# Thirty-two-column products throughout the second attention of a two-layer decoder block on one NeuronCore

## The chip, the cores and the metric

One NeuronCore of a Trainium2 chip runs the whole kernel in one launch. The metric is device time in microseconds, from the first to the last instruction with what lies around the launch; lower is better. The engines are TensorE (PE, with its weight loads shown as PEld), VectorE (DVE), ScalarE (ACT), GpSimd (POOL) and SyncE (SP), which here issues DMAs.

## What is computed

The input x has 4 batches of 256 tokens of 256 features. Two layers follow, each attention and then a feed-forward part, all with a residual. The change touches only the second layer's attention and the feed-forward work done beside it, so the rest is cut here:

```python
x = x + L0_xattn(layernorm(x), ctx, seg_id, ...)     # first attention, 128 keys
x = x + L0_ffn(layernorm(x), ...)                    # experts, top 2 of 8
x = x + L1_xattn(layernorm(x), ctx, ...)             # 1601 keys, 16 heads of 16 features
x = x + L1_ffn(layernorm(x), ...)

def L1_xattn(x, cond, wq, bq, wkv, bkv, wp, bp):
    q = qdq(x) @ qdq(wq).T + bq                      # qdq: int8 fake quantisation
    k, v = split(cond @ wkv.T + bkv)
    attn = softmax(einsum('bnhd,bmhd->bhnm', q, k) / sqrt(16))
    o = einsum('bhnm,bmhd->bnhd', attn, v)
    return qdq(o) @ qdq(wp).T + bp

def L1_ffn(x, W_up, W_down, W_gate, W_expert):
    shared = relu(x @ W_up.T) @ W_down.T
    rw = softmax(top_k(x @ W_gate.T, 2))
    return shared + sum(rw) * (x @ W_expert)
```

## The kernel before

The second attention is cut into 16 quads (`QUADS`): for each batch four quads of four heads. A quad walks over 13 key tiles (`KT`) of 128 keys, the last of 65, so there are 208 steps. The loop at L1533 writes PE's order out by hand. In each step it issues:

- `scores` (L1383, matmul at L1400) for four heads in two halves of two heads: keys as weights (99 rows, 128 columns, bf16), 256 queries as moving data, into banks 2 and 3. Before each half it waits until ScalarE has taken that bank in the step before (`ex_rdy`). ScalarE turns each half into exponentials (L1812).
- `weigh` (L1405, matmul at L1419) for the step before: the values and a column of ones as weights, fp32, 17 columns for each head, the exponentials as moving data. The four heads go to partitions 0, 32, 64 and 96 of bank 6, so each takes a strip of 32 columns of the array.
- what `schedule()` (L102) puts beside the step: chunks of the next quad's score maxima (`max_scores`, L1302, matmul at L1320), two banks of 400 or 401 keys at a time with 128 queries as weights. VectorE reduces both banks at once (L2146) and PE may be two such pairs ahead (`mx_rdy`, L1315). Sixteen of them make up a quad's maxima; they are spread by `pace` between the other products, and end before step 11.
- the other work, all through bank 7: keys of the stages to come (`keys`, L1114, fp32), values of the next batch (`values`, L1123, fp32), the query projection (`turn_xq`, `project_q`, `turn_q`, L1266 to L1292), the turned output of the last quad (`turn_out`, L1424, in step 2), the tail of the last batch with its projection and feed-forward part (`tail`, L1432), and in step 11 the `shift` (L1373, transposes at L1379), which waits for the maxima of the next quad in VectorE's form (`nst`, L2149 to L2157).

Every fp32 matmul of the code appears as two records in the trace.

The keys of a stage leave PE through ScalarE (L1647, L1648), are cut into three bf16 parts by GpSimd (L882), are written to `kscr` in DRAM by SP (L655) and read back stacked, head by head, for each quad (L665). `max_scores` waits for them before a quad's first chunk (L1307).

A matmul that writes 32 rows of a bank uses 32 columns of the array. `QUARTERED` (L74) names three quads, 1, 14 and 15, in which scores (L1397) and the maxima issued in them (L1542) are cut into four such matmuls already; `width` is passed to `max_scores` and to the loop at L1398. All other products have the full width of 128.

Of the kernel before, what the change touches and what calls it, by code (L numbers as in the profile page):

```python
# [70 lines left out]
SORTED = [2 * (b - a) + E - 1 for a, b in GROUPS]  # L71
SFIRST = [0, SORTED[0]]
QUARTER = P // 4
QUARTERED = (1, 14, 15)  # L74
NSORT = sum(SORTED)
PAIRED = [(g, at, min(2, SORTED[g] - at)) for g in range(2) for at in range(0, SORTED[g], 2)]
PAIRS = len(PAIRED)
# [145 lines left out]
def program(nc, x_in, ctx_in, ctx0_in, seg_in, ident_in, tabs_in, kk_in, ones_in, wkvc_in, wkr_in, wkrs_in,  # L223
# [3 lines left out]
    with ExitStack() as ctx:  # L227
# [709 lines left out]
        def _(pe):  # L937
# [173 lines left out]
            far_ids(pe, found, general_tensor)  # L1111


            def keys(s, c, bnk, between=None):  # L1114
                a, n = CH[c]
                for k in range(FC):
                    if k >= 1 and between:
                        between(4 * n)
                    last = mm(bank(bnk)[:, 0:n], wkvT[:, k, (s % 2) * P:(s % 2 + 1) * P], ctxT[:, k, a:a + n],  # L1119
                              start=k == 0, stop=k == FC - 1)  # L1120
                last.then_inc(k_mm, 1)

            def values(b, j, bnk, between=None):  # L1123
                for i in range(2 * j, min(2 * j + 2, KT)):
                    n = P if i < KT - 1 else KLAST
                    for k in range(FC):
                        if i % 2 + k >= 1 and between:
                            between(4 * D)
                        last = mm(bank(bnk)[0:n, (i % 2) * D:(i % 2 + 1) * D], ctxT[:, k, i * P:i * P + n],  # L1129
                                  wkvT[:, k, D:2 * D], start=k == 0, stop=k == FC - 1)  # L1130
                last.then_inc(v_mm, 1)

            NV = (KT + 1) // 2
# [132 lines left out]
            def turn_xq(b):  # L1266
                bank7(xqT_ev, b + 1)
                pe.wait_ge(xq_rdy, b + 1)
                for i in range(2):
                    for c in range(FC):  # L1270
                        at = (i * FC + c) * P
                        last = nc.tensor.transpose(bank(7).bitcast(BF16)[:, at:at + P], xq[i][:, c * P:(c + 1) * P],
                                                   identb[:, :])
                last.then_inc(xqT_mm, 1)

            def project_q(b):
                bank7(q1_rdy, b + 1)
                pe.wait_ge(xqT_ev, b + 1)
                for i in range(2):
                    for k in range(FC):  # L1280
                        last = mm(bank(7)[:, i * D:(i + 1) * D], xqT2[:, i, k, :], wintT[:, 0, k, :], start=k == 0,
                                  stop=k == FC - 1)
                last.then_inc(q1_mm, 1)

            def turn_q(b):
# [97 lines left out]
            def scores(quad, kt, first):  # L1383
                i, b, s = KT * quad + kt, quad // 4, quad // 2
                n = P if kt < KT - 1 else KLAST
                if first == 0:
                    if kt == 0:
                        pe.wait_ge(sh_rdy, quad + 1)
                    if i == 0:
                        pe.wait_ge(ld_ffn, 80)  # L1390
                    if i == 1:
                        pe.wait_ge(v_ev, 2 * NV)
                if i >= 1:
                    pe.wait_ge(ex_rdy, 2 * i - 1 + first // 2)
                for k in (first, first + 1):
                    h = 4 * (quad % 4) + k
                    width = QUARTER if quad in QUARTERED else P  # L1397
                    for r in range(0, n, width):  # L1398
                        z = min(r + width, n)
                        last = mm(bank(2 + first // 2)[r:z, (k - first) * LQ:(k - first + 1) * LQ],  # L1400
                                  kst[0:SROWS + 3, s % 2, h % HALF, kt * P + r:kt * P + z],
                                  qst[0:SROWS + 3, h, b * LQ:(b + 1) * LQ], start=True, stop=True)
                last.then_inc(sc_mm, 1)
# [28 lines left out]
            def tail(b, part, between):  # L1432

                tiles = range(2)
                at = tail_bank(b, part)
                take = bank7 if b + 1 < B else (lambda reader, value: None)
                if b + 1 == B and part in ("turn_o", "turn_x"):

                    for _ in range({"turn_o": 10, "turn_x": 17}[part]):
                        mm(bank(4), wintT[:, 1, 0, 0:P], wintT[:, 1].rearrange("p c n -> p (c n)"), start=True,  # L1440
                           stop=True)
                if part == "turn_o":
                    bank7(oiT_ev, b + 1)
                    pe.wait_ge(oi_rdy, b + 1)
                    for i in tiles:
                        for c in range(FC):
                            at = (i * FC + c) * P
                            last = nc.tensor.transpose(bank(7).bitcast(BF16)[:, at:at + P],
                                                       xq[i][:, c * P:(c + 1) * P], identb[:, :])
                    last.then_inc(oiT_mm, 1)  # L1450
                elif part == "project":
                    bank7(wp_ev, b + 1)
                    pe.wait_ge(oiT_ev, b + 1)
                    for i in tiles:
                        for k in range(FC):
                            last = mm(bank(7)[:, i * D:(i + 1) * D], xqT2[:, i, k, :], wintT[:, 1, k, :],
                                      start=k == 0, stop=k == FC - 1)
                    last.then_inc(wp_mm, 1)
                elif part == "turn_x":
                    take(x3T_ev, b + 1)  # L1460
# [7 lines left out]
                elif part == "up":  # L1468
                    take(up_rdy, b + 1)
                    pe.wait_ge(x3T_ev, b + 1)  # L1470
                    if b == 0:
                        pe.wait_ge(ld_ffn1, 64)
                    for f in range(FC):
                        for k in range(FC):
                            if f + k >= 1:
                                between(4 * D)
                            last = mm(bank(at)[:, f * 2 * P:(f + 1) * 2 * P], wup[:, k, f * P:(f + 1) * P],
                                      hT2[:, :, k, :], start=k == 0, stop=k == FC - 1)
                    last.then_inc(up_mm, 1)
                elif part == "gate":  # L1480
                    take(lg1_rdy, b + 1)
                    for i in tiles:
                        for k in range(FC):
                            last = mm(bank(at)[:, i * E:(i + 1) * E], hT[i][:, k, :], wg[:, k, :], start=k == 0,
                                      stop=k == FC - 1)
                    last.then_inc(rt_mm, 1)
                elif part == "down":
                    take(d_rdy, b + 1)
                    pe.wait_ge(up_rdy, b + 1)
                    for i in tiles:  # L1490
                        for k in range(FC):
                            if i + k >= 1:
                                between(4 * D)
                            last = mm(bank(at)[:, i * D:(i + 1) * D], upT[:, k, i * P:(i + 1) * P], wdn[:, k, :],
                                      start=k == 0, stop=k == FC - 1)
                    last.then_inc(d_mm, 1)
                elif part == "expert":
                    take(y_rdy, 2 * b + 2)
                    for i in tiles:
                        for k in range(FC):  # L1500
                            if i + k >= 1:
                                between(4 * D)
                            last = mm(bank(at)[:, i * D:(i + 1) * D], hT[i][:, k, :], wex[:, k, :], start=k == 0,
                                      stop=k == FC - 1)
                    last.then_inc(y_mm, 1)

            def beside(jobs, between):
                for what, *a in jobs:
                    if what == "shift":
                        shift(*a)  # L1510
                    elif what == "k":
                        s, c = a
                        bank7(k_ev, len(CH) * s + c + 1)
                        if c == 0:
                            pe.wait_ge(ld_ctx, 16 * (s // 2 + 1))
                        keys(s, c, 7, between)
                    elif what == "v":
                        b, j = a
                        bank7(v_ev, NV * b + j + 1)
                        if j == 0:  # L1520
                            pe.wait_ge(ld_ctx, 16 * (b + 1))
                        values(b, j, 7, between)
                    elif what == "out":
                        turn_out(*a)
                    elif what == "tail":
                        tail(*a, between)
                    elif what == "query":
                        query(*a)
# [4 lines left out]
            for quad in range(QUADS + 2):  # L1533
                for kt in range(KT):
# [4 lines left out]
                    total, count = step_work(others), len(maxima)  # L1539
                    passed = [0]  # L1540

                    width = QUARTER if quad in QUARTERED else P  # L1542
                    def pace(columns):

                        passed[0] += columns
                        while maxima and (count - len(maxima)) * total < count * passed[0]:
                            max_scores(*maxima.pop(0)[1:], width)

                    if quad < QUADS:
                        pace(1)  # L1550
# [8 lines left out]
                        weigh(STEPS - 1)  # L1559
                    beside(others, pace)  # L1560
                    while maxima:
                        max_scores(*maxima.pop(0)[1:], width)


        @block.scalar
# [796 lines left out]
```

## Time and profile before

| | us |
|---|---|
| median of 3 runs | 770.42 |
| lowest, highest | 765.66, 775.78 |
| profiled execution | 769.1 |
| its span, first to last instruction | 767.3 |
| span up to the first quad | 308.7 |
| the sixteen quads | 435.7 |
| what follows them | 22.9 |

The span is what the profile shows instruction by instruction; the time of an execution has 1.8 us more around it. Busy times add up the modelled lengths of instructions without counting overlap twice. A matmul's length holds the pipeline that it fills and drains, so neighbours overlap, and distances from start to start tell more than lengths.

### The profile page before, as it was taken

The page shows a single profiled execution, that of the slowest core. Times are in us where ns is not written, and L with a number is a line of the kernel's source. Part 1 is how long each engine was busy: PE and PEld are TensorE (multiplying, and loading weights), DVE is VectorE, ACT ScalarE, POOL GpSimd, SP SyncE. Part 2 cuts the span into 40 slices and gives each one's busy share as a digit, 9 for nine tenths or more (in the row PEclk, how much of TensorE's full clock was granted, in tenths as well). Part 3 has the DMA queues.
Part 4 walks back from the last instruction along what each step waited for, and adds up shares of the span by engine and source line. Part 5 has one row for each costly group of instructions (what it writes and reads, how often), then busy time and mean ns, then how long its engine had stood idle before and what let it go on. Part 6 is the DMA issues. An engine that isn't in the chain of part 4 may idle for free.

```text
span 767.3 us, 14381 instructions
## 1 busy us (share of the span) xinstructions
PE 717.5 (94%) x5640; PEld 419.3 (55%) x5640; DVE 519.8 (68%) x960; ACT 398.3 (52%) x740; POOL 217.3 (28%) x212
## 2 busy tenths in 40 slices
PE   7999999988989899989998999999999999999996
PEld 4445767765868774444444455543546554445534
DVE  4977989553653428778786777776676667687714
ACT  2100443545544541667665665566574666574870
POOL 2398313131473135407025050015023004100000
PEclk9999999999999999999998999999999999799999
DMA  9900000204277878915944917402964600730000
GB/s 303 361 0 1 1 2 1 86 0 180 84 260 243 175 150 143 139 34 110 126 107 113 130 15 152 57 1 107 157 79 109 100 1 1 148 47 15 3 2 15
DMA packets 40365, 72.05 MB, mean 94 GB/s; under 512 B 6308, under 2 KB 27684, under 8 KB 39397
## 3 DMA queue, kind: packets, MB, share of 16 engines
q1 hardware_dynamic: 37416, 60.39, 36.6%
q0 software_dynamic: 2736, 9.07, 4.9%
q10 hardware_dynamic: 144, 1.64, 0.7%
q8 instruction: 47, 0.77, 0.5%
q14 instruction: 22, 0.18, 0.1%
HBM read 48.66 MB, written 22.42 MB: 93 GB/s over the span
## 4 chain that ended last, share of the span: by engine, by line
PE 57%; DVE 20%; issue 12%; ACT 4%; POOL 4%; DMA 3%; SPq 0%; POOLq 0%; DVEq 0%; ACTq 0%
PE ps L1419 10%; PE ps L1320 9%; PE ps L1400 8%; PE ps L1129 6%; PE ps L1119 5%; DVE small L2146 4%; POOL r L801 2%; PE ps L1043 2%; PE ps L1086 2%; PE ps L1229 2%; PE ps L1074 2%; DVE small L1952 1%; DVE r L1920 1%; DMA r<-xscr 1%; DVE r L1927 1%
## 5 line engine op out<-in xcount | busy, mean ns | idle before, releaser
L2146 DVE TENSOR_REDUCE small<-ps 128x2 f32<-128x800 f32 (+3 forms) x272 | 252.3, 940 | 96.3 <-PE ps L1320 94.8
L1812 ACT ACTIVATE r<-ps 128x512 f32<-128x512 f32 (+1 forms) x416 | 225.7, 596 | 77.5 <-PE ps L1400 75.1
L1320 PE MATMUL ps<-r 96*128 96x401 bf16 (+3 forms) x686 | 136.5, 340 | 3.3 <-DMA r<-qscr 1.2
L1400 PE MATMUL ps<-r 99*128 99x256 bf16 (+3 forms) x1288 | 134.9, 276 | 3.2 <-ACT r L1812 1.4
L1419 PE MATMUL ps<-r 128*17 128x256 f32 (+1 forms) x1664 | 133.1, 392 | 0.3 <-ACT r L1812 0.3
L1400 PEld LDWEIGHTS ps<-r 99*128 99x128 bf16 (+3 forms) x1288 | 78.4, 98 | 54.5 <-ACT r L1812 19.6
L882 POOL TENSOR_TENSOR r<-r 128x401 bf16<-128x401 f32 (+3 forms) x72 | 66.4, 954 | 91.1 <-ACT r L1648 90.1
L1320 PEld LDWEIGHTS ps<-r 96*128 96x128 bf16 (+1 forms) x686 | 42.1, 98 | 77.2 <-issue 38.5
L1129 PE MATMUL ps<-wkvT,r 128*128 128x256 f32 (+1 forms) x208 | 58.2, 406 | 1.1 <-ACT r L1659 0.8
L1119 PE MATMUL ps<-r,wkvT 128*128 128x400 f32 (+1 forms) x128 | 53.6, 523 | 1.2 <-DVE x L1958 0.8
L1419 PEld LDWEIGHTS ps<-r 128*17 128x17 f32 (+1 forms) x1664 | 31.2, 96 | 38.7 <-issue 37.0
L921 POOL TENSOR_TENSOR small<-small 128x2 f32<-128x2 f32 x4 | 2.8, 697 | 167.3 <-DVE small L2235 167.3
L810 POOL TENSOR_TENSOR r<-r,small 128x1024 f32<-128x1024 f32 x16 | 30.1, 1899 | 67.3 <-DVE small L1953 67.3
L1129 PEld LDWEIGHTS ps<-wkvT,r 128*128 128x128 f32 (+1 forms) x208 | 38.4, 196 | 15.4 <-issue 6.1
L801 POOL TENSOR_TENSOR r<-r 64x512 f32<-64x512 f32 x32 | 40.4, 1264 | 13.5 <-DVE r L1927 11.0
L1625 ACT ACTIVATE r<-r 128x1024 f32<-128x1024 f32 x16 | 16.1, 1048 | 48.9 <-DVE r L1943 48.9
L1659 ACT ACTIVATE r<-ps 128x512 f32<-128x512 f32 (+1 forms) x28 | 15.9, 566 | 48.8 <-PE ps L1129 48.8
L1647 ACT ACTIVATE r<-ps,bk 128x400 f32<-128x400 f32 (+1 forms) x32 | 19.1, 596 | 38.6 <-PE ps L1119 38.6
L1605 ACT ACTIVATE r<-ps 128x512 f32<-128x512 f32 x32 | 17.4, 595 | 38.5 <-PE ps L1059 38.5
L1043 PEld LDWEIGHTS ps<-r 128*128 128x128 f32 x256 | 33.6, 192 | 1.8
L1043 PE MATMUL ps<-r 128*128 128x128 f32 x256 | 33.7, 275 | 0.0
L1119 PEld LDWEIGHTS ps<-r,wkvT 128*128 128x128 f32 x128 | 21.4, 189 | 19.7 <-issue 6.2
(260 smaller groups left out, 964.4 us busy)
## 6 DMA issues: line engine op xcount, KB each, us to landing
r<-kscr SPq DMA_DIRECT2D x90, 200.1 KB, 8.4
kscr<-r SPq DMA_DIRECT2D x18, 400.2 KB, 3.5
r<-in_ctx_dram SPq DMA_DIRECT2D x3, 1601.0 KB, 6.7
r<-xscr SPq DMA_DIRECT2D x14, 256.0 KB, 4.5
yscr<-r SPq DMA_DIRECT2D x14, 256.0 KB, 4.0
xscr<-hT SPq DMA_DIRECT2D x1, 2432.0 KB, 21.8
kscr<-r POOLq DMA_DIRECT2D x6, 400.2 KB, 4.0
r<-qscr SPq DMA_DIRECT2D x18, 128.0 KB, 5.5
```

The source lines that it names most:

```text
L801: nc.gpsimd.tensor_tensor(q, q, ropet[n % 2][at, :], ALU.add).then_inc(q_rdy, 1)
L810: nc.gpsimd.tensor_tensor(sm[t % 2][:, heads, :], sm[t % 2][:, heads, :], rec0[t % 2][:, heads].unsqueeze(2).to_broadcast([P, H // 2, K0]) ...
L882: last = nc.gpsimd.tensor_tensor(into[:, a:a + n], kf[s][:, a:a + n], of[:, a:a + n], ALU.subtract)
L1043: last = mm(bank(g)[:, k * K0:(k + 1) * K0], qf(h)[:, at], kf0[h % 2][:, b * K0:(b + 1) * K0], start=False, stop=True, skip_group_check=True)
L1119: last = mm(bank(bnk)[:, 0:n], wkvT[:, k, (s % 2) * P:(s % 2 + 1) * P], ctxT[:, k, a:a + n], start=k == 0, stop=k == FC - 1)
L1129: last = mm(bank(bnk)[0:n, (i % 2) * D:(i % 2 + 1) * D], ctxT[:, k, i * P:i * P + n], wkvT[:, k, D:2 * D], start=k == 0, stop=k == FC - 1)
L1320: last = mm(bnk[r:r + width, 0:m], qst[0:SROWS, h, q0 + r:q0 + r + width], kst[0:SROWS, s % 2, h % HALF, a:a + m], start=True, stop=True)
L1400: last = mm(bank(2 + first // 2)[r:z, (k - first) * LQ:(k - first + 1) * LQ], kst[0:SROWS + 3, s % 2, h % HALF, kt * P + r:kt * P + z], qs ...
L1419: last = mm(bank(6)[32 * k:32 * k + VW, 0:LQ], vx[0:n, b % 2, kt, h, :], pr[i % 3][0:n, k * LQ:(k + 1) * LQ], start=kt == 0, stop=kt == KT ...
L1647: fn(kf[s][:, a:a + n], bank(bnk)[:, 0:n], ACT.Identity, bias=bk[:, s % 2:s % 2 + 1])
L1812: fn(pr[i % 3][0:n, 512 * half:512 * half + 512], bank(2 + half)[0:n, :], ACT.Exp, scale=SCALE1).then_inc(ex_rdy, 1)
L2146: v.tensor_reduce(into, made, AX_X, ALU.max).then_inc(mx_rdy, 1)
```

## The change

`QUARTERED` goes. Two helpers are new: `product` issues a matmul as one for each `width` rows of its output, and `turn` does the same for a bf16 transpose. Scores and the maxima of quads 1 to 15 always use 32 columns. Keys and values do when they are issued beside the quads (`beside`); where they are issued ahead of the quads they keep 128. The transposes and projections of the queries use 32 for batches 1 to 3, and the tail's products for batches 0 to 2. The fp32 transposes (`turn_out`, `turn_q`, `turn_x`), the shift and weighing stay as they were. No wait, no semaphore, no buffer and no order of products is altered, and no other engine's code.

```diff
-QUARTERED = (1, 14, 15)
...
+            def product(into, weights, moving, width, k=0, steps=1):
+                n = weights.shape[1]
+                for r in range(0, n, width):
+                    z = min(r + width, n)
+                    last = mm(into[r:z], weights[:, r:z], moving, start=k == 0, stop=k == steps - 1,
+                              skip_group_check=width < P)
+                return last
+
+            def turn(into, src, width):
+                for r in range(0, src.shape[1], width):
+                    last = nc.tensor.transpose(into[r:r + width], src[:, r:r + width], identb[:, :])
+                return last
...
-                    last = mm(bank(bnk)[:, 0:n], wkvT[:, k, (s % 2) * P:(s % 2 + 1) * P], ctxT[:, k, a:a + n],
-                              start=k == 0, stop=k == FC - 1)
+                    last = product(bank(bnk)[:, 0:n], wkvT[:, k, (s % 2) * P:(s % 2 + 1) * P], ctxT[:, k, a:a + n],
+                                   width, k, FC)
...
-                        last = mm(bank(bnk)[0:n, (i % 2) * D:(i % 2 + 1) * D], ctxT[:, k, i * P:i * P + n],
-                                  wkvT[:, k, D:2 * D], start=k == 0, stop=k == FC - 1)
+                        last = product(bank(bnk)[0:n, (i % 2) * D:(i % 2 + 1) * D], ctxT[:, k, i * P:i * P + n],
+                                       wkvT[:, k, D:2 * D], width, k, FC)
...
-                        last = nc.tensor.transpose(bank(7).bitcast(BF16)[:, at:at + P], xq[i][:, c * P:(c + 1) * P],
-                                                   identb[:, :])
+                        last = turn(bank(7).bitcast(BF16)[:, at:at + P], xq[i][:, c * P:(c + 1) * P],
+                                    P if b == 0 else QUARTER)
...
-                    width = QUARTER if quad in QUARTERED else P
-                    for r in range(0, n, width):
-                        z = min(r + width, n)
+                    for r in range(0, n, QUARTER):
+                        z = min(r + QUARTER, n)
...
+                width = QUARTER if b + 1 < B else P
...
-                        keys(s, c, 7, between)
+                        keys(s, c, 7, between, QUARTER)
...
-                        values(b, j, 7, between)
+                        values(b, j, 7, between, QUARTER)
...
-                            max_scores(*maxima.pop(0)[1:], width)
+                            max_scores(*maxima.pop(0)[1:], QUARTER)
```

The projection of the queries (L1281) and the tail's `project`, `up`, `gate`, `down` and `expert` (L1456 to L1503) are changed in the same way as the keys, with `width`.

## Rows read from the trace of the kernel before

**Rows 1.** The page: busy time by engine, share of the span, instructions
```profile
PE 717.5 (94%) x5640; PEld 419.3 (55%) x5640; DVE 519.8 (68%) x960; ACT 398.3 (52%) x740; POOL 217.3 (28%) x212
```

**Rows 2.** Windows: all quads, quad 1, quad 3: us, busy by engine, PEclk, DMA share
```profile
308.70:744.40 435.70, 418.25 (x4112) 212.13 (x4109) 314.57 (x517) 283.76 (x526) 86.41 (x92) 0.98 0.45 77
...
335.10:360.80 25.70, 22.51 (x451) 12.21 (x440) 20.90 (x32) 18.05 (x34) 13.91 (x15) 1.00 0.34 48
...
383.60:413.60 30.00, 27.57 (x225) 13.07 (x224) 25.02 (x39) 19.68 (x38) 14.69 (x15) 0.97 0.38 109
```

**Rows 3.** Groups of PE by form, whole span: shapes, count, busy us, mean ns
```profile
L1419 PE MATMUL ps<-r 128*17 128x256 f32 x1536 | 122.2, 390 | 0.0
...
L1484 PE MATMUL ps<-r,hT 128*128 128x8 f32 x32 | 4.1, 255 | 0.0
...
L1448 PE MATMUL ps<-identb,xq 128*128 128x128 bf16 x16 | 1.6, 220 | 1.6 <-DVE xq L2213 1.6
```

**Rows 4.** Timeline of PE, a plain step of quad 4: start, length, line, shape, count
```profile
419.63 0.63 PE L1419 MATMUL ps<-r 128*17 128x256 f32 x8
420.19 0.51 PE L1320 MATMUL ps<-r 96*128 96x400 bf16 x2
420.54 0.60 PE L1400 MATMUL ps<-r 99*128 99x256 bf16 x4
421.07 0.63 PE L1419 MATMUL ps<-r 128*17 128x256 f32 x8
```

**Rows 5.** Timeline of PE, plain steps of quad 1
```profile
348.88 0.61 PE L1400 MATMUL ps<-r 99*32 99x256 bf16 x16
349.32 0.61 PE L1419 MATMUL ps<-r 128*17 128x256 f32 x8
349.75 0.52 PE L1320 MATMUL ps<-r 96*32 96x401 bf16 x8
350.10 0.77 PE L1400 MATMUL ps<-r 99*32 99x256 bf16 x16
350.69 0.61 PE L1419 MATMUL ps<-r 128*17 128x256 f32 x8
...
351.91 0.61 PE L1419 MATMUL ps<-r 128*17 128x256 f32 x8
```

**Rows 6.** Timeline of PE, step with values; first row: only the records before 422.9
```profile
422.78 0.41 PE L1419 MATMUL ps<-r 128*17 128x256 f32 x4
...
423.34 0.70 PE L1129 MATMUL ps<-wkvT,r 128*128 128x256 f32 x2
423.87 0.51 PE L1320 MATMUL ps<-r 96*128 96x400 bf16 x2
424.22 1.46 PE L1129 MATMUL ps<-wkvT,r 128*128 128x256 f32 x6
425.51 0.51 PE L1320 MATMUL ps<-r 96*128 96x401 bf16 x2
```

**Rows 7.** Waits, 308 to 744 us: us in total, times, longest
```profile
PEld ps L1419 <- issue: 37.0, 169, 0.4
...
PE ps L1379 <- DVE nst L2157: 9.0, 10, 2.4
```

**Rows 8.** Timeline of GpSimd, SP and PE, the stacked keys for quad 4
```profile
350.17 11.16 POOL L882 TENSOR_TENSOR r<-r 128x401 bf16<-128x401 f32 x12
...
366.47 5.49 SPq L665 DMA_DIRECT2D r<-kscr  x12
...
378.91 0.52 PE L1320 MATMUL ps<-r 96*128 96x401 bf16 x2 [0.36 <-DMA r<-kscr]
```

**Rows 9.** Timeline at quad 3's shift, then windows with PE's clock at 0.50
```profile
409.95 0.61 PE L1379 MATMUL ps<-identb,nst 128*3 128x128 bf16 x8 [2.38 <-DVE nst L2157]
...
411.50:418.30 6.80, 6.80 (x31) 3.38 (x26) 2.52 (x3) 2.66 (x6) 1.78 (x2) 0.50 0.68 194
534.40:537.80 3.40, 3.40 (x19) 1.48 (x18) 1.34 (x2) 1.95 (x3) 0.84 (x1) 0.50 0.51 197
```

More of the change, by code:

```diff
@@ L1111, in _, with keys @@
             far_ids(pe, found, general_tensor)
-            def keys(s, c, bnk, between=None):
+            def product(into, weights, moving, width, k=0, steps=1):
[9 more added lines that the diff above has]
+                return last
+            def keys(s, c, bnk, between=None, width=P):
                 a, n = CH[c]
@@ L1118, in keys, with values @@
                         between(4 * n)
-                    last = mm(bank(bnk)[:, 0:n], wkvT[:, k, (s % 2) * P:(s % 2 + 1) * P], ctxT[:, k, a:a + n],
-                              start=k == 0, stop=k == FC - 1)
+                    last = product(bank(bnk)[:, 0:n], wkvT[:, k, (s % 2) * P:(s % 2 + 1) * P], ctxT[:, k, a:a + n],
+                                   width, k, FC)
                 last.then_inc(k_mm, 1)
-            def values(b, j, bnk, between=None):
+            def values(b, j, bnk, between=None, width=P):
                 for i in range(2 * j, min(2 * j + 2, KT)):
@@ L1280, in project_q @@
                     for k in range(FC):
-                        last = mm(bank(7)[:, i * D:(i + 1) * D], xqT2[:, i, k, :], wintT[:, 0, k, :], start=k == 0,
-                                  stop=k == FC - 1)
+                        last = product(bank(7)[:, i * D:(i + 1) * D], xqT2[:, i, k, :], wintT[:, 0, k, :],
+                                       P if b == 0 else QUARTER, k, FC)
                 last.then_inc(q1_mm, 1)
@@ L1447, in tail @@
                             at = (i * FC + c) * P
-                            last = nc.tensor.transpose(bank(7).bitcast(BF16)[:, at:at + P],
-                                                       xq[i][:, c * P:(c + 1) * P], identb[:, :])
+                            last = turn(bank(7).bitcast(BF16)[:, at:at + P], xq[i][:, c * P:(c + 1) * P], width)
                     last.then_inc(oiT_mm, 1)
@@ L1455, in tail @@
                         for k in range(FC):
-                            last = mm(bank(7)[:, i * D:(i + 1) * D], xqT2[:, i, k, :], wintT[:, 1, k, :],
-                                      start=k == 0, stop=k == FC - 1)
+                            last = product(bank(7)[:, i * D:(i + 1) * D], xqT2[:, i, k, :], wintT[:, 1, k, :], width,
+                                           k, FC)
                     last.then_inc(wp_mm, 1)
@@ L1476, in tail @@
                                 between(4 * D)
-                            last = mm(bank(at)[:, f * 2 * P:(f + 1) * 2 * P], wup[:, k, f * P:(f + 1) * P],
-                                      hT2[:, :, k, :], start=k == 0, stop=k == FC - 1)
+                            last = product(bank(at)[:, f * 2 * P:(f + 1) * 2 * P], wup[:, k, f * P:(f + 1) * P],
+                                           hT2[:, :, k, :], width, k, FC)
                     last.then_inc(up_mm, 1)
@@ L1483, in tail @@
                         for k in range(FC):
-                            last = mm(bank(at)[:, i * E:(i + 1) * E], hT[i][:, k, :], wg[:, k, :], start=k == 0,
-                                      stop=k == FC - 1)
+                            last = product(bank(at)[:, i * E:(i + 1) * E], hT[i][:, k, :], wg[:, k, :], width, k, FC)
                     last.then_inc(rt_mm, 1)
@@ L1493, in tail @@
                                 between(4 * D)
-                            last = mm(bank(at)[:, i * D:(i + 1) * D], upT[:, k, i * P:(i + 1) * P], wdn[:, k, :],
-                                      start=k == 0, stop=k == FC - 1)
+                            last = product(bank(at)[:, i * D:(i + 1) * D], upT[:, k, i * P:(i + 1) * P], wdn[:, k, :],
+                                           width, k, FC)
                     last.then_inc(d_mm, 1)
@@ L1502, in tail @@
                                 between(4 * D)
-                            last = mm(bank(at)[:, i * D:(i + 1) * D], hT[i][:, k, :], wex[:, k, :], start=k == 0,
-                                      stop=k == FC - 1)
+                            last = product(bank(at)[:, i * D:(i + 1) * D], hT[i][:, k, :], wex[:, k, :], width, k, FC)
                     last.then_inc(y_mm, 1)
@@ L1540, in _ @@
                     passed = [0]
-                    width = QUARTER if quad in QUARTERED else P
                     def pace(columns):
@@ L1561, in _ @@
                     while maxima:
-                        max_scores(*maxima.pop(0)[1:], width)
+                        max_scores(*maxima.pop(0)[1:], QUARTER)
         @block.scalar
```

## The prediction

> **What bounds the kernel now.** I read the page's engine totals first, then the windows by stage, then single steps in the timeline, and last the waits. The engine totals put TensorE (PE) at 717.5 of 767.3 us [rows 1]. The windows place the change: everything it touches lies between 308.7 and 744.4 us, the sixteen quads of the second attention. There PE is busy 418.3 of 435.7 us, VectorE (DVE) 314.6 and ScalarE (ACT) 283.8 [rows 2]. So PE sets the pace, and nothing outside this stretch moves.
>
> Busy is not streaming, though. Each step of a quad (208 in all: 13 key tiles for 16 quads) issues scores at L1400, weighing at L1419 and one or more maxima at L1320. Weighing always writes 17-row strips, one per head, in the four 32-column parts of the array; everything else uses all 128 columns, except in quads 1, 14 and 15. Read start to start, not by length, since the lengths overlap. In a plain step of 128 columns scores start at 420.54 and weighing at 421.07, 0.53 us later, and from weighing (419.63) to the maxima (420.19) it is 0.56; the whole step is 419.63 to 421.07, 1.44 us [rows 4]. In quad 1, where these products are 32 wide, the same two distances are 0.44 (348.88 to 349.32) and 0.43 (349.32 to 349.75) [rows 5]. The matmuls are as many columns long in both, so about 0.09 and 0.12 us, 0.21 per step, is lost where the array goes from 128 columns to 32 and back. The waits show the same from the side of the weight loads: L1419's load waits 169 times, 13 steps of 13 quads, with no releaser that the profile shows [rows 7]. In my count of matmul starts the 435.7 us hold 355 such switches, at 0.097 us each in the median: 34 us.
>
> **What the change does, term by term.** It makes the last products that share a step with weighing 32 wide: scores and maxima in the 13 other quads, and in all quads the keys, values, query projection and tail. Full width stays at the transposes of L1428 (quad's output), L1291 and L1465. I sort the 208 steps by what they can save.
>
> Plain steps (66, scores, weighing, one maximum): not the whole 0.21. Quad 1 shows what comes next: its steps alternate, 349.32 to 350.69 is 1.37 us, where the 16 score matmuls take 0.77 instead of 0.61 because the second half waits for an exponential, and the neighbours are 1.22 [rows 5]. The mean of 1.22 and 1.37 is 1.295, so 1.44 - 1.295 = 0.145 us each: 66 x 0.145 = 9.6 us.
>
> Steps with fp32 keys, values or a tail product (49): PE has 1.7 us more to do in them, so ACT and DVE are not near, and the whole 0.21 counts. A third piece comes on top. The first two records of values after weighing take 0.53 us (423.34 to 423.87), but six in a row 1.29 (424.22 to 425.51), 0.43 for two: the first fp32 load after a switch is not hidden, 0.10 us [rows 6]. 49 x 0.31 = 15.2 us.
>
> Steps of middling work (27 without a transpose that stays wide): between these, I take 0.17: 4.6 us. Fourteen steps hold a wide transpose directly after weighing; they keep both switches: 0.
>
> The steps with the shift (13): PE waits at L1379 for DVE's last maximum and the shift behind it, 9.0 us in ten waits [rows 7]. What PE saves ahead of it mostly turns into wait: 0.1 each, 1.3 us.
>
> Quad 1 itself has 11 switches left, around its keys and query projection, and two unhidden loads: 13 x 0.1 = 1.3 us. Quads 14 and 15: nothing. Sum: 9.6 + 15.2 + 4.6 + 1.3 + 1.3 = 32.0 us.
>
> Against it: **the stacked keys in quad 2.** At 378.91 PE waits 0.36 us for a DMA from kscr, before the first maximum of quad 4. Behind that wait stands a chain that a faster PE doesn't shorten: GpSimd's twelve passes from 350.17 to 361.33, the write to kscr behind them, the twelve reads from 366.47 [rows 8]. Quad 2's savings up to its eleventh step, about 1.8 us, become a longer wait: -1.8. The same loads in quads 4, 8 and 12 land 8 us and more ahead of need, so only this one bites.
>
> **Cost of the new narrow forms.** The record count of PE grows by some 4,200, every product being four. For bf16 scores and maxima rows exist: 16 narrow scores take 0.61 us where four wide take 0.60 [rows 4, 5]: nothing. For fp32 on 32 columns of weights no row exists. Lower bound 0: weighing is fp32 with four strips, and its first four records lie within 0.41 us though one lasts 0.39 [rows 3, 6], so the parts run side by side. Upper bound: the four quarters one behind the other. I take 0, as the shape differs from weighing only in 32 for 17 columns and in sharing the moving tensor. The small ones: the bf16 transposes of 128 columns (24 of them, L1272 and L1448, 220 ns each [rows 3]) and the gate (eight-column products, 255 ns each [rows 3]). Bounds: 0 if a set of four starts as closely as weighing's do, and 24 x 0.1 = 2.4 us plus a doubled gate, 3 x 1.0 us. I take 1.0 us, near the lower end, since weighing's row is nearest.
>
> The Trainium skill speaks against quartering here: "TensorE: Matmul & The Clock Gate" (Part 1) says that start to start never drops below about 25 ns however small the matmul. By that four quarter transposes take 100 ns for 53, about 1.1 us over 24. The row does not bear it out for different strips: weighing's four lie within about 20 ns. "TensorEngine Tiling (Array Packing)" (Restrictions) says that column tiling disables Fast Weight Load; four loads of 96 ns one behind the other would make the narrow scores 1.5 us a step, while the trace has 0.44.
>
> **The clock.** It fell to half (1.2 GHz) for 6.8 us at 411.5, just behind PE's longest wait at L1379 (2.38 us at 409.95), and for 3.4 us at 534.4 behind the like wait of quad 7 [rows 9]. A wait of over 2 us appears newly in quad 2 at 378. If a half-clock stretch of 3.4 us follows, it costs 1.7; the 1.65 us gap in quad 1 had none. I charge 1.2 us.
>
> Total: 32.0 - 1.8 - 1.0 - 1.2 = 28.0 us off the profiled execution of 769.1 us (span 767.3): 741.1. The median of the runs, 770.4, is 1.3 above that execution, and the runs spread 765.7 to 775.8, so I give 742.
>
> **Rivals.**
> *Absorbed by DVE and ACT (chance 0.12).* DVE is busy 25.0 of 30.0 us in quad 3, so there the average says 5 us of room, but it must also run its chunks in time; only two pairs of banks lie between it and PE. If plain and middling steps save half of what I said and the 49 heavy ones 0.2, it is 4.8 + 2.3 + 9.8 + 2.6 - 4 = 15.5: 755. Against: 1.295 us is measured with the same mix of maxima.
> *More half clock (0.10).* The waits for DVE at the shift grow by about 0.2 in each quad, and three to four more stretches like those of now (3.4 to 6.8 us) come, half of each lost: 5 to 14 us, 747 to 756. For it speak the two stretches of now [rows 9]. Against: quad 1 ran at full clock with narrow products [rows 2].
> *Slower: fp32 quarters don't overlap (0.04).* If each quarter's two records must end before the next quarter begins, a 256-column product gets 3 x 0.21 = 0.64 us longer and a 400-column one 1.0. There are 52 of values and 36 of the tail, 48 of keys: 88 x 0.64 + 48 x 1.0 = 104 us, so 845. It decides the sign from about 0.2 us per product on (28/136). Against: weighing's row.
> *The loads of the narrow fp32 products aren't hidden (0.05).* 0.1 us on each of 136: 14 us, so 756.
> *More than I say (0.09).* The whole 0.21 in the plain steps and no half clock at 411: 4 to 9 us more, 733 to 738.
> My forecast, 738 to 747: 0.60.
>
> **Numbers.** Range 733 to 757. A measurement of this kernel can tell about 2% (15 us) from no change; below 755 counts as faster: 0.60 + 0.09, most of the second rival and half of the absorbed and unhidden cases, 0.85. Within 2%: 0.10. Slower: 0.05.
>
> **What would show it.** Right: weighing to maximum 0.43 us in every quad; a plain step 1.22 or 1.37; a step with values 3.3 instead of 3.6 us; quad 2 as long as before, with a wait of some 2 us for kscr at its end; quads 14 and 15 unchanged. Wrong: two records of one fp32 quarter set over more than 0.45 us, waits of L1320 for DVE in every step, or stretches of half clock where there were none.

## The result and the profile after

| | before | changed |
|---|---|---|
| median, us | 772.75 (765.66 to 775.78, 4 runs) | 797.86 (794.07 to 803.21, 4 runs) |
| ratio | 1 | 1.034, interval 1.024 to 1.045 |
| span of the profiled execution, us | 767.3 | 792.3 |
| first quad to the end of the last, us | 435.7 | 460.2 |

Slower by 25 us, where 28 us less was forecast. Here and below, medians take every execution, while ratios and their 95% intervals leave out those in a slower state with a lower granted clock, into which some executions of any of these kernels fall (five of the ten with six loads at a time, below, the profiled one among them). First the page of the changed kernel, by engine, PE's granted clock, and the queue that brings instructions.

```profile
span 792.3 us, 22913 instructions
...
PE 699.3 (88%) x9906; PEld 444.4 (56%) x9906; DVE 517.6 (65%) x960; ACT 398.9 (50%) x740; POOL 217.7 (27%) x212
...
PEclk9999999999999999799989899999999999989999
...
q8 instruction: 80, 1.31, 0.7%
```

PE is busy for less time than before (699.3 against 717.5 us, [rows 1]) in a longer span. The window of all the quads says it in one row (stretch, PE's busy time and count, weight loads, DVE, ACT, GpSimd, clock, DMA share and rate):

```profile
309.20:769.40 460.20, 398.09 (x8362) 236.39 (x8354) 312.44 (x517) 284.23 (x526) 86.22 (x91) 0.95 0.43 74
```

Against [rows 2] PE is busy 20.2 us less (398.1 for 418.3) and idle 44.7 us more (62.1 for 17.4), which makes the 24.5 us by which the quads grew. The loss is idle time. DVE's and ACT's totals are those of before. What has grown is the code: 9,906 matmuls for 5,640, and 80 packets of instructions where the page of before has this line:

```profile
q8 instruction: 47, 0.77, 0.5%
```

The single steps came out as forecast. Timeline of PE, plain steps of quad 1 and then steps of quad 4 with and without values (L1432 is weighing, L1334 the maxima, L1413 the scores, L1118 every product of the new helper):

```profile
360.27 0.52 PE L1334 MATMUL ps<-r 96*32 96x401 bf16 x8
360.61 0.77 PE L1413 MATMUL ps<-r 99*32 99x256 bf16 x16
361.20 0.61 PE L1432 MATMUL ps<-r 128*17 128x256 f32 x8
361.64 0.52 PE L1334 MATMUL ps<-r 96*32 96x400 bf16 x8
...
437.12 0.39 PE L1432 MATMUL ps<-r 128*17 128x256 f32 x4
437.34 0.60 PE L1118 MATMUL ps<-wkvT,r 128*32 128x256 f32 x8
437.77 0.52 PE L1334 MATMUL ps<-r 96*32 96x400 bf16 x8
438.12 1.47 PE L1118 MATMUL ps<-wkvT,r 128*32 128x256 f32 x24
439.41 0.52 PE L1334 MATMUL ps<-r 96*32 96x401 bf16 x8
439.76 0.61 PE L1413 MATMUL ps<-r 99*32 99x256 bf16 x16
440.19 0.61 PE L1432 MATMUL ps<-r 128*17 128x256 f32 x8
```

Weighing to maximum is 0.44 us (361.20 to 361.64; [rows 4] had 0.56). The first fp32 product after weighing takes 0.43 us (437.34 to 437.77), where [rows 6] had 0.53, and 24 narrow records take 1.29, as 6 wide ones did. So the fp32 products do run four abreast, and no switch is left in these steps. Then comes this, some 6 us later in the same quad:

```profile
446.13 0.53 PE L1334 MATMUL ps<-r 96*32 96x401 bf16 x8
446.48 0.62 PE L1413 MATMUL ps<-r 99*32 99x256 bf16 x14
453.48 0.40 PE L1413 MATMUL ps<-r 99*32 99x256 bf16 x2 [6.38 <-issue]
453.49 1.24 PE L1432 MATMUL ps<-r 128*17 128x256 f32 x8
```

PE stops after the fourteenth of sixteen score matmuls, in the middle of one head, where the code has no wait. "issue" says that nothing in the profile released it. The waits of PE over all quads:

```profile
PE ps L1334 <- issue: 15.6, 3, 6.7
PE ps L1413 <- issue: 14.3, 3, 6.4
PE ps L1118 <- issue: 8.7, 2, 4.7
PE ps L1393 <- DVE nst L2167: 8.1, 8, 2.4
...
PE ps L1432 <- issue: 1.6, 2, 1.0
```

That is 15.6 + 14.3 + 8.7 + 1.6 = 40.2 us in ten stops, eight of them of 3 us and more; before, PE had none at these lines. They fall in quads 0, 2, 3, 4, 6, 8, 10 and 12. In quads without one about the forecast gain is there (28.0 us over 13 quads is 2.2 each), in quads with one it is lost (windows of the changed kernel: quads 5, 9 and 3, then the 6.5 us behind the stop in quad 3):

```profile
466.30:495.50 29.20, 27.80 (x618) 17.07 (x618) 23.28 (x43) 17.61 (x35) 11.86 (x13) 1.00 0.40 86
594.40:623.30 28.90, 27.44 (x616) 16.67 (x613) 23.28 (x43) 17.62 (x34) 11.84 (x13) 1.00 0.36 79
394.90:430.40 35.50, 28.03 (x534) 15.10 (x538) 25.32 (x39) 19.90 (x38) 14.24 (x15) 0.90 0.22 75
...
398.90:405.40 6.50, 6.30 (x88) 3.38 (x88) 2.98 (x3) 2.71 (x6) 0.00 (x0) 0.51 0.01 3
```

Before, quads 5 and 9 took 31.0 and 31.1 us:

```profile
446.20:477.20 31.00, 30.60 (x244) 17.17 (x236) 23.44 (x43) 17.53 (x34) 11.81 (x13) 1.00 0.41 82
...
568.20:599.30 31.10, 30.67 (x245) 17.20 (x238) 23.54 (x43) 17.58 (x35) 11.80 (x13) 1.00 0.46 85
```

Quad 3 has grown from 30.0 to 35.5, and behind its stop the clock is at half (0.51). Within the quads the clock's records show nine stretches at half with 47.7 us together, against three with 20.4 before (the two of [rows 9] and a third of 10.2 us from 653.9 on).

**What the stops wait for.** PE's instructions come in packets of 16 KB (1.31 MB in 80). A packet holds 256 instructions: if all of PE's instructions in the trace are counted (20,245, which fill 80 packets), the eight long stops stand exactly a multiple of 256 apart. A matmul and its load are two, so a packet holds 128 matmuls. How long one lasts can be read from a window's count. Two windows of PE alone, the first of before (256 matmuls, two packets), the second of the changed kernel (260):

```profile
625.00:659.70 34.70, 33.02 (x256) 0.92 0.10 37
```

```profile
652.50:665.30 12.80, 12.71 (x260) 1.00 0.02 4
```

The columns are the stretch, PE's busy time and count, its clock, and the DMA's share and rate. In these windows a packet lasts 17 us before and 6.4 us after. Over all the stretches in which PE does not stop, it is 14 to 19 us before where the products are wide, and 4.4 to 8.9 us after, 6.1 in the median. I counted PE's instructions against the starts of the instruction packets: in quiet stretches packet k starts within 1 to 2 us of the moment at which PE enters packet k - 1, so the code comes one packet ahead. In stretches in which the stacked keys load, it starts late, at most 9.3 us, in quad 4 (PE enters packet k - 1 at 440.8, packet k starts at 450.1). All eight long stops begin where PE has used up its last packet, and end 3.2 to 3.4 us after the late one starts. So a stop is the lateness and these 3.3 us less the time that a packet lasts: 9.3 + 3.4 - 6.3 = 6.4 us in quad 4. Before, fetches beside such loads were late too, five of them by 5 to 8 us in the same count, and cost nothing, since a packet lasted 14 us and more. The DMA queues of the changed kernel from 440.8 to 450.0 us, and from 450.0 to 452.0:

```profile
q1 hardware_dynamic: 470, 1.20, 105.7%
```

```profile
q1 hardware_dynamic: 91, 0.24, 98.5%
q8 instruction: 1, 0.02, 5.3%
```

For 9.2 us q1, SP's data queue, has the DMA engines to itself, and then the one packet comes.

### The profile page after: what moved, and what is told of

Its sections match the earlier page's. It is cut to its first block, busy times and chain, and to the rows that moved or that the text cites. A ratio compares the mean times of both kernels' runs of the same rounds, so it can differ in the third digit from the quotient of the medians.

```text
span 792.3 us, 22913 instructions
## 1 busy us (share of the span) xinstructions
PE 699.3 (88%) x9906; PEld 444.4 (56%) x9906; DVE 517.6 (65%) x960; ACT 398.9 (50%) x740; POOL 217.7 (27%) x212
## 3 DMA queue, kind: packets, MB, share of 16 engines
q8 instruction: 80, 1.31, 0.7%
## 4 chain that ended last, share of the span: by engine, by line
PE 55%; DVE 18%; issue 17%; ACT 4%; POOL 3%; DMA 2%; SPq 0%; POOLq 0%; DVEq 0%; ACTq 0%
PE ps L1118 13%; PE ps L1334 9%; PE ps L1413 8%; PE ps L1432 8%; DVE small L2156 3%; PE ps L1243 3%; POOL r L800 2%; PE ps L1042 2%; PE ps L1085 2%; PE ps L1073 2%; ACT r L1822 2%; DVE small L1962 1%; PE ps L1276 1%; DVE r L1930 1%; DVE r L1937 1%
## 5 line engine op out<-in xcount | busy, mean ns | idle before, releaser
L1334 PE MATMUL ps<-r 96*32 96x400 bf16 (+3 forms) x1952 | 156.2, 348 | 18.9 <-issue 15.6
L1413 PE MATMUL ps<-r 99*32 99x256 bf16 (+1 forms) x3264 | 152.0, 281 | 20.2 <-issue 14.3
L1432 PE MATMUL ps<-r 128*17 128x256 f32 (+1 forms) x1664 | 140.6, 392 | 1.9 <-issue 1.6
L1413 PEld LDWEIGHTS ps<-r 99*32 99x32 bf16 (+1 forms) x3264 | 86.3, 99 | 74.9 <-ACT r L1822 27.9
L1334 PEld LDWEIGHTS ps<-r 96*32 96x32 bf16 (+1 forms) x1952 | 61.9, 99 | 79.1 <-issue 36.1
L1118 PE MATMUL ps<-wkvT,r 128*32 128x256 f32 (+1 forms) x512 | 58.6, 403 | 5.9 <-issue 4.7
L1118 PE MATMUL ps<-r,wkvT 128*32 128x400 f32 (+3 forms) x416 | 55.3, 511 | 5.4 <-issue 4.0
L1432 PEld LDWEIGHTS ps<-r 128*17 128x17 f32 (+1 forms) x1664 | 50.9, 101 | 7.0 <-issue 4.1
L1118 PEld LDWEIGHTS ps<-wkvT,r 128*32 128x32 f32 (+1 forms) x512 | 34.2, 131 | 20.3 <-issue 6.4
L1615 ACT ACTIVATE r<-ps 128x512 f32<-128x512 f32 x32 | 17.4, 594 | 38.5 <-PE ps L1058 38.5
L1243 PE MATMUL ps<-r 128*128 x120 | 30.1, 394 | 3.3 <-issue 1.9
```

The lines of the kernel that those rows point to most:

```text
L1118: last = mm(into[r:z], weights[:, r:z], moving, start=k == 0, stop=k == steps - 1, skip_group_check=width < P)
L1243: last = mm(bank(2 + n % 2)[:, t * D:(t + 1) * D], xsT[:, t, k, :], gu[:, k, bass.ds(owners[n][t], D)], start=k == 0, stop=k == FC - 1)
L1334: last = mm(bnk[r:r + width, 0:m], qst[0:SROWS, h, q0 + r:q0 + r + width], kst[0:SROWS, s % 2, h % HALF, a:a + m], start=True, stop=True)
L1432: last = mm(bank(6)[32 * k:32 * k + VW, 0:LQ], vx[0:n, b % 2, kt, h, :], pr[i % 3][0:n, k * LQ:(k + 1) * LQ], start=kt == 0, stop=kt == KT ...
```

## The experiments

Theory F: the fetch of PE's code is late behind the loads of stacked keys, and denser code makes that count. Rival N: narrow products stop PE by themselves. The kernel before ran beside each batch (median 767 to 768 us).

**The loads cut short.** In `stack_quad`:

```diff
-                eng.dma_start(kst[g * DH:(g + 1) * DH, s % 2, heads],
-                              kscr[s % 2, j].rearrange("(h d) k -> d h k", d=DH)[:, heads])\
+                n = KEYS if quad < 4 else 16
+                eng.dma_start(kst[g * DH:(g + 1) * DH, s % 2, heads, 0:n],
+                              kscr[s % 2, j].rearrange("(h d) k -> d h k", d=DH)[:, heads, 0:n])\
```

> The changed kernel, but the loads of the stacked keys for quads 4 to 15 bring 16 of 1601 keys for each head (the other keys are then those of an earlier batch, so the output is another); all semaphores, waits and PE's code are as in the changed kernel. Theory F (code fetch): PE's instructions come in pages of 16 KB, one ahead; a fetch that is asked for while the stacked keys load starts 6 to 12 us late, and a page of narrow products lasts only 5 to 6 us. Then the seven long stops after 330 us go, with the half clock behind them; the one in quad 0 (6.9 us), beside loads that are still long, stays: 748 to 755 us. Rival N (narrow products stop PE by themselves, whatever the DMAs do): the stops stay, 790 to 800 us.

Measured 751.15 us, ratio 0.983 (0.976 to 0.990). The long stops behind quad 0 are gone (one of 1.0 us is left in quad 1), and the one in quad 0, whose loads are still long, stands (waits of PE, this kernel):

```profile
PE ps L1394 <- DVE nst L2168: 9.5, 10, 2.4
PE ps L1335 <- issue: 7.8, 1, 7.8
```

PE's code is the same here, so rival N falls. The control, the same edit in the kernel before:

> The kernel before with the same short loads (16 of 1601 keys for quads 4 to 15, so another output). It is the control for what freed DMA engines give by themselves. Theory F: no stop to remove, since a page of wide products lasts 16 us: only the wait for kscr in quad 2 goes, 768 to 772 us. If the loads cost PE or VectorE something in another way (SBUF, semaphores), it gains as much as the kernel with short loads and narrow products does: below 755 us.

766.08 us, ratio 1.000 (0.997 to 1.004), 2 us under the expected range: the loads cost the wide kernel nothing.

**Is it bytes or the queue?** The full loads, but fewer at a time. SP waits in `stack_quad` until all it has sent have landed:

```diff
+                if quad >= 4 and g in (2, 4):
+                    eng.wait_ge(stacked(quad)[0], stacked(quad)[1] - 96 + 16 * g)
+                if quad >= 4 and g == 0 and quad % 2 == 1:
+                    eng.wait_ge(*stacked(quad - 1))
```

> The changed kernel with its full loads, but SP sends the twelve loads of stacked keys two at a time and waits until both have landed. Theory F with the delay made by what is queued ahead: a fetch starts at most some 3 us late, the stops go or shrink under 2 us; the keys for quad 4 come some 4 us later and PE waits for them in quad 2: 752 to 762 us. If the delay comes from the busy memory or engines and not from the queue, the stops stay: 790 us and more. Rival N: 790 to 800 us.

761.90 us, ratio 0.993 (0.989 to 0.997): at the upper edge of what was expected.

```profile
PE ps L1338 <- issue: 9.2, 2, 7.3
PE ps L1338 <- DMA r<-kscr: 8.6, 2, 4.7
```

The 7.3 us is the stop in quad 0, whose loads were not paced; of the others three are left, of 1.9, 1.4 and 0.5 us. In their place PE now waits for the keys themselves, 8.6 us in quads 2 and 12. The next three pace the loads of all quads from 2 on (and SP waits for quad 3's before it sends the feed-forward weights), three, six, and two with threes where the keys are needed soonest:

```diff
+                size = 3        # 6; or 3 if quad in (4, 14) else 2
+                if quad >= 2 and 0 < g and g % size == 0:
+                    eng.wait_ge(stacked(quad)[0], stacked(quad)[1] - 96 + 16 * g)
+                if quad >= 3 and g == 0 and quad % 2 == 1:
+                    eng.wait_ge(*stacked(quad - 1))
```

> The changed kernel, the loads of stacked keys for quads 2 to 15 sent three at a time (the kernel with paired loads left quads 2 and 3 as they were). Theory F with the delay made by the queue ahead: the stop in quad 0 goes (7.5 us and a half-clock stretch), fetches are up to 5 us late against pages of 5 to 6 us, so stops of at most 1 to 2 us; the wait for keys in quad 2 falls from 4.9 to some 3 us, in quad 12 from 4.1 to 2: 746 to 754 us.

> As before this one, but six at a time. It is the dose between three and twelve. Theory F: fetches 6 to 9 us late, stops of 1 to 4 us in each stretch with loads, with some half clock: 762 to 785 us. If only the number of bytes counted and not what is queued ahead, it would be near 798.

> As with triples, but pairs everywhere except for the first sets that are needed soonest (quads 4 and 14), which go in triples. Theory F: no stop over 1 us anywhere, wait for keys in quad 2 some 3 us and in quad 12 some 2 us: 744 to 752 us.

| loads at a time | most that a fetch was late, us | stops of PE by issue, us | median, us | ratio to before |
|---|---|---|---|---|
| 12 (the change) | 9.3 | 40.2 | 797.9 | 1.034 (1.024 to 1.045) |
| 6 | 6.5 | 26.1 | 771.9 | 1.000 (0.995 to 1.005) |
| 3 | 3.8 | 1.6 | 746.3 | 0.978 (0.970 to 0.985) |
| 2, threes for quads 4 and 14 | 3.6 | 1.5 | 748.5 | 0.978 (0.973 to 0.984) |

The lateness of a fetch goes with the number of loads sent at once, at equal bytes, and the stops all but vanish once it stays, with the 3.3 us on top, about within the time that a packet lasts. Pacing also leaves gaps between the groups: q1 takes 90% of the DMA engines' time around the loads for quads 6 and 7 with twelve at a time (433 to 459 us) and 65% with three (413 to 440 us). Whether the depth of the queue or these gaps let the fetch in sooner the runs do not separate. The waits of PE with three at a time, and the window of its quads:

```profile
PE ps L1399 <- DVE nst L2173: 8.1, 8, 2.4
PE ps L1340 <- DMA r<-kscr: 5.1, 2, 2.7
...
PE ps L1438 <- issue: 1.0, 1, 1.0
PE ps L1340 <- issue: 0.6, 1, 0.6
```

```profile
308.20:718.60 410.40, 381.28 (x8366) 222.43 (x8354) 312.37 (x517) 283.35 (x526) 86.05 (x91) 0.99 0.44 82
```

410.4 us for the quads, where [rows 2] had 435.7: 25.3 us less, and 21 us less in the median; the ratio puts it at 2.2%, between 1.5 and 3.0. This is the fastest of all kernels tried. Pacing alone gives nothing, as its control shows, the same edit in the kernel before:

> The kernel before with the loads of stacked keys three at a time: the control for the best version. Theory F: pages last 16 us, no fetch is missed in either, and the keys for quad 4 come 2 to 3 us later: 768 to 774 us. If paced loads help by themselves, it gains as much as the changed kernel did by them: below 755.

768.00 us, ratio 1.001 (0.997 to 1.004).

**Narrow where nothing loads.** `now[0]`, the width of everything in a step, is 32 in quads 1, 3, 5, 7, 9, 11, 13, 14 and 15 and else 128; loads as in the kernel before:

```diff
+NARROW = (1, 3, 5, 7, 9, 11, 13, 14, 15)
...
+                now[0] = QUARTER if quad in NARROW or quad >= QUADS else P
```

> Everything in a step is at full width in quads 0, 2, 4, 6, 8, 10 and 12, in which the stacked keys load, and narrow in the nine others; loads as before. Theory F: code pages last 16 us where fetches are late, so nearly no stop (one may stay at the end of quads 5 and 9, where loads begin), and quads 3, 5, 7, 9, 11 and 13 keep the 14 us that they gained in the kernel with paired loads: 752 to 762 us. Rival (any narrow fp32 product costs, the gain is only where loads are paced): 770 us or more.

758.69 us, ratio 0.989 (0.982 to 0.997). Stops of 2.9, 0.9 and 0.7 us are left, the longest at the start of quad 13, where quad 12's loads have hardly ended.

**Scores and maxima alone.** `keys`, `values`, the query projection and the tail get width `P` again.

> Scores and maxima narrow in all quads, keys, values, query projection and tail at full width as in the kernel before. PE has some 1,000 of the 4,200 added records fewer, but each fp32 product stands between switches again. Theory F: pages in steps with values last longer, a few of the eight stops go, 775 to 795 us. Rival N2 (it is the narrow fp32 products that stop PE): no long stops at all, and 750 to 760 us.

804.38 us, ratio 1.049 (1.040 to 1.059): slower than the full change, which neither theory had. It has 26.3 us of stops by issue (14.2 + 10.4 + 1.7), so fewer, as F has it; but a wide fp32 product now stands between narrow maxima. Timeline of PE, a step with values in quad 6:

```profile
500.72 0.63 PE L1432 MATMUL ps<-r 128*17 128x256 f32 x8
501.28 0.70 PE L1118 MATMUL ps<-wkvT,r 128*128 128x256 f32 x2
501.91 0.53 PE L1334 MATMUL ps<-r 96*32 96x401 bf16 x8
502.37 1.56 PE L1118 MATMUL ps<-wkvT,r 128*128 128x256 f32 x6
503.86 0.53 PE L1334 MATMUL ps<-r 96*32 96x400 bf16 x8
504.21 0.61 PE L1413 MATMUL ps<-r 99*32 99x256 bf16 x16
504.65 0.61 PE L1432 MATMUL ps<-r 128*17 128x256 f32 x8
```

It takes 3.93 us (500.72 to 504.65). The all-wide step took 3.61 ([rows 6] from 422.78 on, up to this row of before):

```profile
426.39 0.40 PE L1419 MATMUL ps<-r 128*17 128x256 f32 x2
```

The all-narrow one took 3.29 (to 440.19; the row at 437.12 shows the later half of a weighing that began 0.22 us before). A half-made change keeps four switches in such a step. As an estimate, 49 such steps at 0.64 us more than the all-narrow one are 31 us, against the 14 us that it has less of stops.

**Denser code without new narrow products.** The kernel before, weighing's moving data in four pieces:

```diff
-                    last = mm(bank(6)[32 * k:32 * k + VW, 0:LQ], vx[0:n, b % 2, kt, h, :],
-                              pr[i % 3][0:n, k * LQ:(k + 1) * LQ], ...)
+                    for q in range(0, LQ, 64):
+                        last = mm(bank(6)[32 * k:32 * k + VW, q:q + 64], vx[0:n, b % 2, kt, h, :],
+                                  pr[i % 3][0:n, k * LQ + q:k * LQ + q + 64], ...)
```

> The kernel before, its wide products as they are, but weighing's 256 moving columns cut into four matmuls of 64: 24 more matmuls in a step, some 5,000 in all, and no new narrow product. The loads of 17 columns (96 ns) now stand against 53 ns of streaming, which costs up to 0.4 us a step by itself, 80 us: 800 to 900 us. Theory F: pages last some 6 us, so stops with no releaser appear in the stretches with loads, 15 to 45 us more than in the next kernel. Rival N (it needs the new narrow products): no such stops.

> The kernel just named with the loads of stacked keys three at a time. Theory F: no stop over 1 us, 15 to 45 us less than with twelve at a time. Rival N: the same time as with twelve.

909.10 us with twelve loads at a time, 884.73 with three: 24 us apart, from kernels whose PE code is the same. The first stops as the changed kernel does (timeline of PE, quad 2):

```profile
403.20 1.10 PE L1420 MATMUL ps<-r 128*17 128x64 f32 x24
408.42 0.79 PE L1420 MATMUL ps<-r 128*17 128x64 f32 x8 [4.11 <-issue]
```

The second has no stop by issue on PE at all. The stops of the first add up to 14.3 us, five in all; another 2.5 us are longer waits at the shift (5.0 for 2.5), and the rest of the 24 was not taken apart. The cut itself cost 117 us, more than the 80 that I had given it.

## Why the prediction was wrong

**The step that failed** is the opening of the cost of the new narrow forms: "The record count of PE grows by some 4,200, every product being four", after which only the array's time was priced, at 1.0 us. The count was right (9,906 - 5,640 = 4,266). Its price was not in the array but in bringing the code: 40.2 us of stops. The runs with short loads, with three loads at a time and with weighing in 64s show it from three sides. The evidence that I took for nothing, narrow scores in quads 1, 14 and 15, came from quads beside which no stacked keys load; and one sign was on the page of before, 47 packets of instructions for PE's 11,280 matmuls and weight loads.

**The clock.** I charged 1.2 us, for one new stretch at half. There are nine where three stood before, 27 us longer together. Eight begin in one of the eight long stops or within 1.2 us of its end, as in quad 3 above: an effect of the same cause. The ninth is behind the shift's wait in quad 7, as before. In 10.8 of the 47.7 us PE stood still anyway; it worked at half speed for 36.9 us, before for all of the 20.4, so the clock cost about 8 us more. The prediction also read only two of the three stretches of before and left out the longest. The rival "more half clock" named the form but put it on DVE's waits, which did not grow (8.1 us in eight for 9.0 in ten, [rows 7]). The sum closes to 5 us: 28 forecast, less 40 and 8, is 20 slower; 25 was measured. The idle time grew by 44.7 us, of which the stops are 40.2; the other 4.5 are shorter waits.

**The gain.** With the loads three at a time the profiled span is 741.5 us, 25.8 under before (25.3 of it in the quads), against 28.0 forecast. That it comes so near is in part luck. In the quads PE's busy time fell by 37.0 us (381.3 for 418.3), and 7 of these are the clock's: this execution worked at half speed for 5.7 us, the one of before for 20.4, where the forecast had the clock cost 1.2 us. The products themselves thus gave some 30 us, near the 31 forecast (32.0 - 1.0). But idle time grew by 11.7 us (29.1 for 17.4): 4.7 for the stacked keys, 1.6 in stops, and 5.4 in short waits, for ScalarE at the scores above all (3.8 us for 1.4). That is the rival "Absorbed by DVE and ACT" at less than half of its price; the forecast had nothing for it beyond the plain steps and the shift. At an equal clock the gain is thus about 18 us. Plain steps take 1.22 and 1.37 us in turn, steps with values 3.29 for 3.61, and quads 14 and 15 are unchanged; those terms held. The switch cost is 0.2 us a step as read.

**The stacked keys in quad 2.** The wait was found in the right place. It never shows in the changed kernel itself, since the stops there keep PE behind the keys. With three loads at a time it is 2.7 us for the 2 forecast; how much of it is the pacing's own doing the runs don't tell. A second such wait came up in quad 12, where I had said there were 8 us to spare: there it is made by the pacing.

**The fp32 quarters.** Taken at nothing; the rows after show 0.43 us per product, equal to the wide one. The rivals "don't overlap" and "loads not hidden" are both out. The one slower rival that I priced was thus the wrong one.

## What to carry to other kernels

Cutting a product into pieces costs instructions, and these have a bandwidth and a latency of their own: divide the time of a stretch by its packets of 256 instructions, and compare that with the longest delay that a fetch has beside the data DMAs issued there, plus the time until it can be used (3.3 us here). Where a packet lasts less than that, pace the DMAs (a few at a time, with a wait until they have landed) or keep the dense code out of that stretch. An idle of PE by "issue" within one line's run of matmuls, with an instruction packet starting just before its end, is the mark of it; and a change that removes shape switches should remove them all: half made, it left four in a step with values, which took 3.93 us for 3.61 with none of it and 3.29 with all.

## What the runs showed of the hardware

PE's code comes 16 KB at a time and one packet ahead. This is what the Trainium skill says in "Runtime: NRT & Kernel Launch" (Instruction fetch mechanics): blocks of 256 instructions, the next fetched while the current one runs, with the cost of a boundary "mostly hidden". The trace agrees on size and order; hidden it was at 14 to 19 us per packet, and not at about 6 us beside twelve queued loads of 200 KB.

A fetch starts late beside data sent before it, up to 9.3 us with twelve loads at a time, 6.5 with six, under 4 with three or two, though it goes by a queue of its own; PE can use it 3.2 to 3.4 us after its start. Why a queue of its own doesn't spare it the wait was not tried.

A switch between 128-column and 32-column products costs about 0.10 us each way on PE (0.12 and 0.09 in a plain step of [rows 4] against [rows 5]), and 0.10 more before the second record of a wide fp32 product; four narrow products side by side stream as fast as one wide one, fp32 too (24 narrow fp32 records in 1.29 us, as six wide ones).
